# Routing of a mixture of experts: per batch with sorted rows, or in two groups with sorted cards and gathered rows

## What was changed

Nothing is routed in the loop. C1 ends a batch with a copy of its logits into SBUF (`logits`), and its normalised rows are stored in token order in DRAM (`rows_dram`). Batches 0 to 11 are routed together in the iterations 16 and 17 and batches 12 to 15 in the last one, by the same arithmetic on wider tiles (24 and 8 tiles of 128 tokens at once), with a scan for the ranks. Only a card of two words, token and gate, is scattered to its sorted place. SyncE loads 40 and later 31 card tiles into SBUF. GpSimd gathers the rows of each tile by the tokens on its cards and scatters the results by the same tokens. The tiles of the first plan are 40 (52 before), and 10 tiles are interleaved with the last batch (8 before). The order strings are changed to suit.

```diff
-N_SURE = ((2 * (B - 1) * S - E * (P - 1)) // P) // 2 * 2
+GROUPS = ((0, B - 4), (B - 4, B))
+N_SURE = ((2 * GROUPS[0][1] * S - E * (P - 1)) // P) // 2 * 2
...
-N_DRAIN = 8
-N_EARLY = 8
+N_DRAIN = 10
...
+                        after(sp, t, "norm", n, 2)
+                        sp.dma_start(rows_dram[bass.ds(n * S, S), :].rearrange("(t p) c -> p t c", p=P), t["h6"][:, :, :]) \
+                          .then_inc(t["sem"]["rows_out"], 16)
...
+            def load_cards(i):
+
+                lo, n = ((0, N_SURE), (N_SURE, N_LATE))[i]
+                with sp.Fori(lo, lo + n) as j:
+                    row = sp.value_load(plan[0:1, 1, bass.ds(j, 1)], min_val=0, max_val=E * CAP)
+                    sp.dma_start(cards[:, bass.ds(j, 1)].rearrange("p o c -> p (o c)"), cards_dram[bass.ds(row, P), :]) \
+                      .then_inc(cards_in[i], 16)
...
-                        after(pool, t, "pos", n, 1)
-                        if isinstance(n, int) and n == B - 1:
-                            pool.wait_ge(padded, 16 * (E + 1))
-                            for j in (N_EARLY - 2, N_EARLY - 1):
-                                landed(pool, h_in, j, j % 2)
-                        carry(pool, t, 121)
-                        for e in range(2):
-                            for tile in range(TB):
-                                pool.indirect_dma_start(
-                                    hs_dram[:, :], bass.IndirectOffsetOnAxis(ap=t["posi"][:, e, tile:tile + 1], axis=0),
-                                    t["h6"][:, tile, :], None).then_inc(s["sorted"], 16)
...
+            def gather(j, q):
+
+                if j < N_SURE:
+                    pool.wait_ge(cards_in[0], 16 * N_SURE)
+                else:
+                    pool.wait_ge(cards_in[1], 16 * N_LATE)
+                if j >= 2:
+                    pool.wait_ge(hT_ps, j - 1)
+                rows = GROUPS[0][1] * S if j < N_SURE else B * S + P
+                pool.indirect_dma_start(hin[:, q], None, rows_dram[0:rows, :],
+                                        bass.IndirectOffsetOnAxis(ap=cards[:, j, 0:1], axis=0)).then_inc(h_in[q], 16)
...
             def scatter(j, q):
 
-                pool.wait_ge(to_sb, j + 1)
                 pool.wait_ge(e_y_sb, j + 1)
...
+            def scatter_cards(i):
+
+                n = N_CARDS[i] // 2
+                pool.wait_ge(placed, i + 1)
+                for tile in range(n):
+                    for k in range(2):
+                        pool.indirect_dma_start(cards_dram[:, :], bass.IndirectOffsetOnAxis(ap=card_at[:, k, tile:tile + 1], axis=0),
+                                                card[:, tile, k, :], None).then_inc(carded, 16)
+                    yield
...
-            with pool.Fori(0, (NJ - 1 - N_DRAIN) // 2) as i:
-                scatter(2 * i + N_DRAIN, 0)
-                scatter(2 * i + N_DRAIN + 1, 1)
-            scatter(NJ - 1, 0)
+            after(pool, tC1, "rows_out", B, 0)
+            for j in range(N_DRAIN, NJ):
+                if j + 2 < NJ:
+                    gather(j + 2, j % 2)
+                scatter(j, j % 2)
...
-            def load(j, q):
-
-                if isinstance(j, int) and j == N_EARLY:
-                    after(act, tC1, "sorted", B, 0)
-
-                row = act.value_load(plan[0:1, 1, bass.ds(j, 1)], min_val=0, max_val=E * CAP)
-                act.dma_start(hin[:, q], hs_dram[bass.ds(row, P), :]).then_inc(h_in[q], 16)
-
-            def rows_sb(j, q, load_next=True):
+            def rows_sb(j, q):
...
-                if load_next:
-                    act.wait_ge(gate_sb, j + 1)
-                    load(j + 2, q)
...
-                        yield from route(t, n, step)
+                        after(dve, t, "r_ps", n, 1)
+                        dve.tensor_copy(logits[:, bass.ds(n, 1)].rearrange("p o c -> p (o c)"), t["ps"][:, 1, 0:TB * E]) \
+                           .then_inc(s["logits"], 1)
+                        yield
...
-            def row_gate(j, q):
...
-            def targets(j, q):
...
+ROUTE = {
+    16: {
+        "SP": "ddD",
+        "Pool": "ddbdbccbrrdrbrrrrDrCrr",
```

More of the change, by code:

```diff
@@ L132 @@
               st_ps=1, st_sb=1, o_ps=2, o_sb=2, oT_ps=1, oT=1, y_ps=1, x_out=1, step=4),
-    "C1": dict(_CROSS, mx=2, shift_p=2, r_ps=2, r_shift=1, r_exp=1, gates=1, pos=1, sorted=2 * TB * 16,
-               stored=16, step=36),
+    "C1": dict(_CROSS, mx=2, shift_p=2, r_ps=1, logits=1, rows_out=16, stored=16, step=6),
 }
@@ L147, in mega_kernel @@
         cv_dram = nc.dram_tensor("values_of_context", [2, B * SC, D], F32).ap()
-        hs_dram = nc.dram_tensor("sorted_rows", [E * CAP + P, ROW], F32).ap()
+        rows_dram = nc.dram_tensor("rows", [B * S + P, D], F32).ap()
+        cards_dram = nc.dram_tensor("sorted_cards", [E * CAP + P, 2], I32).ap()
         tab = sb("tab", [P, TAB_W])
@@ L201, in build_layers @@
         tA, tC0, tL, tC1 = (T[n] for n in STREAMS)
-        tC1["h6"] = sb("h6_C1", [P, TB, ROW])
-        tC1["posi"] = sb("posi_C1", [P, 2, TB], I32)
+        tC1["h6"] = sb("h6_C1", [P, TB, D])
+        logits = sb("logits", [P, B, TB * E])
+        NT = TB * max(hi - lo for lo, hi in GROUPS)
+        rk, hot0, hot1, chosen, place_a = (sb(n, [P, NT, E]) for n in ("rk", "hot0", "hot1", "chosen", "place"))
+        best = sb("best", [P, 3, NT])
+        card = sb("card", [P, NT, 2, 2], I32)
+        card_at = sb("card_at", [P, 2, NT], I32)
+        cards = sb("cards", [P, NJ, 2], I32)
         tC0["x_in"], tL["x_in"], tC1["x_in"] = tA["x_out"], tC0["x_out"], tL["x_out"]
@@ L233, in build_layers @@
         e8 = at_home("e8", [P, 8, E])
[L234 to L237, removed]
+        hin = at_home("hin", [P, 2, D])
+        hT = at_home("hT", [P, 2, KD, P])
+        th = at_home("th", [P, 2, FF])
+        inner = at_home("inner", [P, 2, FF])
+        y = at_home("y", [P, 2, D])
+        innerT = at_home("innerT", [P, 2, NC, P])
+        ticks = at_home("ticks", [P, 2])
+        pads = sb("pads", [P, 2], I32)
+        gate = cards[:, :, 1].bitcast(F32)
         gu = ps[:, 0:4].rearrange("p (q g) n -> p q g n", g=2)
@@ L253, in build_layers @@
         e_y_ps, e_y_sb = sem("e_y_ps"), sem("e_y_sb")
-        mine_done, gate_sb = sem("mine_done"), sem("gate_sb")
-        to_sb = sem("to_sb")
+        route_step, route_shift, route_exp, route_ps = (sem(n) for n in ("route_step", "route_shift", "route_exp", "route_ps"))
+        gates, placed = sem("gates"), sem("placed")
+        carded = sem("carded")
+        cards_in = [sem(f"cards_in{i}") for i in range(2)]
         ticked = sem("ticked")
@@ L258, in build_layers @@
         out_stored = sem("out_stored")
-        PLAN_SURE, PLAN_LATE = 18, 18
-        PAD_ROWS = 3 * P
-        N_PADS = 2
+        PLAN_SURE, PLAN_LATE = 17, 18
+        N_PADS = 3
+        N_CARDS = [2 * TB * (hi - lo) for lo, hi in GROUPS]
         LAST = B - 1 + max(LAG.values())
@@ L319, in carry, with run @@
             eng.tensor_tensor(t["small"][:, col:col + 1], table("row"), table("row"), ALU.add)
-        def run(eng, engine, stages, it, context, tiles, late):
+        def run(eng, engine, stages, it, context, route, tiles, late):
             programs = {}
@@ L325, in run @@
                 programs["x"] = context
+            if isinstance(it, int) and it in ROUTE:
+                programs["r"] = route
             if isinstance(it, int) and it == LAST:
@@ L332, in run @@
                         programs[turn.upper() if head else turn] = stages[name](n, head)
-            for turn in (FILL[it] if isinstance(it, int) and it in FILL else DRAIN if isinstance(it, int) and it == LAST else ORDER)[engine]:
+            for turn in (FILL[it] if isinstance(it, int) and it in FILL else ROUTE[it] if isinstance(it, int) and it in ROUTE
+                         else DRAIN if isinstance(it, int) and it == LAST else ORDER)[engine]:
                 if turn in programs:
@@ L348, in iterate @@
                     between[it]()
-                run(eng, engine, stages, it, context, tiles, late)
+                run(eng, engine, stages, it, context, route, tiles, late)
         programs = ctx.enter_context(ExitStack())
@@ L467, in other_weights, with last_cards @@
                     load_weights(e)
[L468 to L475, removed]
                 for e in range(E // 2, E):
                     announce(e)
+            def last_cards():
+                sp.wait_ge(pads_ready, N_PADS)
+                sp.wait_ge(carded, 16 * sum(N_CARDS))
+                for e in range(E + 1):
+                    row = E * CAP if e == E else sp.value_load(row_now[0:1, e:e + 1], min_val=0, max_val=E * CAP)
+                    sp.dma_start(cards_dram[bass.ds(row, P), :], pads[:, :]).then_inc(padded, 16)
+                sp.wait_ge(plan_step, PLAN_SURE + PLAN_LATE)
+                sp.wait_ge(padded, 16 * (E + 1))
+                load_cards(1)
             def none():
@@ L604, in scatter @@
```

(218 more changed lines are left out.)

117 lines of the change are left out of this document (18 added, 99 removed).

## What the kernel has to compute

```python
x = x + _L0_attn_ref(_layernorm(x), ...)
x = x + _L0_xattn_ref(_layernorm(x), ctx_1024, ctx_1024, mask, ...)
x = x + _L0_ffn_ref(_layernorm(x), ...)
x = x + _L1_attn_ref(_layernorm(x), ...)
x = x + _L1_xattn_ref(_layernorm(x), ctx_1024, ctx_1024, ...)
x = x + _L1_ffn_ref(_layernorm(x), router_w, w13, w2)

def _L1_ffn_ref(x, router_w, w13, w2):
    logits = jnp.einsum('bsh,eh->bse', x, router_w)
    probs = jax.nn.softmax(logits, axis=-1)
    weights, indices = jax.lax.top_k(probs, 2)
    weights = weights / (weights.sum(axis=-1, keepdims=True) + 1e-06)
    gate, up = jnp.split(jnp.einsum('bsh,ehi->bsei', x, w13), 2, axis=-1)
    y = jnp.einsum('bsei,eih->bseh', jax.nn.silu(gate) * up, w2)
    y_sel = jnp.take_along_axis(y, indices[..., None], axis=2)
    return (y_sel * weights[..., None]).sum(axis=2)
```

## Where the time went without the edit

| | |
|---|---|
| time, median of 3 runs | 1881.69 us (1878.84 to 1882.23) |
| profiled execution, its own time | 1880.68 us |
| its span | 1878.8 us |
| TensorE busy | 1627.8 us (87%) |
| VectorE, ScalarE, GpSimd busy | 1016.7, 771.9, 548.2 us |
| mean granted clock of TensorE | 0.92 |

### One profiled run, no edit

The page is one execution under the profiler, slowest core; times in us unless marked ns, Lnnn a source line. Parts: engine busy times, 40 slices in busy tenths (PEclk is TensorE's granted clock), DMA queues, the critical chain, the costliest instruction groups (busy, mean ns, idle before and its releaser), DMA issues. The chain is left out here.

```text
span 1878.8 us, 32851 instructions
## 1 busy us (share of the span) xinstructions
PE 1627.8 (87%) x9842; PEld 1237.3 (66%) x9843; DVE 1016.7 (54%) x2911; ACT 771.9 (41%) x1786; POOL 548.2 (29%) x839
## 2 busy tenths in 40 slices
PE   3778898988989989889898898987869999999995
PEld 3656676866768768677686776855545556665563
DVE  1145576766767667685676866755354333333331
ACT  2334364463644636446265363533313233333331
POOL 2012224133242332422424324232112322222222
PEclk9878898999989999999899998988669999999998
DMA  5310111111101111011111111130061222222224
GB/s 172 81 34 17 20 22 23 27 31 29 22 21 29 27 29 22 21 40 16 29 22 26 35 15 30 26 147 21 8 224 35 51 42 45 44 43 42 45 45 109
DMA packets 201768, 82.96 MB, mean 44 GB/s; under 512 B 158212, under 2 KB 196596, under 8 KB 199924
## 3 DMA queue, kind: packets, MB, share of 16 engines
q1 hardware_dynamic: 173248, 49.96, 11.7%
q0 software_dynamic: 13296, 17.83, 5.5%
q10 hardware_dynamic: 15172, 14.50, 2.7%
HBM read 47.64 MB, written 38.80 MB: 46 GB/s over the span
## 5 line engine op out<-in xcount | busy, mean ns | idle before, releaser
L1239 PE MATMUL ps<-w_experts,hT 128*128 x568 | 263.4, 606 | 5.3 <-issue 2.6
L561 POOL TENSOR_TENSOR s_C<-s_C,small_C 128x616 f32<-128x616 f32 x64 | 84.7, 1324 | 413.1 <-DVE small_C L1438 413.1
L1239 PEld LDWEIGHTS ps<-w_experts,hT 128*128 128x128 f32 x568 | 103.2, 192 | 115.5 <-issue 115.3
L1710 DVE SCALAR_TENSOR_TENSOR th<-th,ps 128x512 f32<-128x512 f32 x71 | 48.8, 688 | 208.0 <-ACT th L839 208.0
L1036 PEld LDWEIGHTS ps<-vmain_C,pT_C 128*128 128x128 f32 x1024 | 132.8, 198 | 26.5 <-ACT pT_C L721 16.0
L1036 PE MATMUL ps<-vmain_C,pT_C 128*128 128x34 f32 x1024 | 136.3, 279 | 11.6 <-ACT pT_C L721 11.5
L1260 PE MATMUL ps<-w_experts,innerT 128*128 x568 | 136.1, 383 | 1.3 <-ACT innerT L853 0.8
L713 ACT ACTIVATE s_C<-s_C 128x512 f32<-128x512 f32 x128 | 80.9, 632 | 112.7 <-DVE s_C L1442 49.9
L606 POOL DMA_INDIRECT sum_scratch<-y,to x71 | 110.5, 1556 | 35.7 <-issue 35.7
L1260 PEld LDWEIGHTS ps<-w_experts,innerT 128*128 128x128 f32 x568 | 103.5, 192 | 13.6 <-issue 2.2
L1433 DVE TENSOR_TENSOR s_C<-ps,tab 128x616 f32<-128x616 f32 x32 | 25.6, 800 | 157.9 <-PE ps L1021 156.4
(11 more groups left out here) (270 smaller groups left out, 3749.7 us busy)
## 6 DMA issues: line engine op xcount, KB each, us to landing
hin<-sorted_rows ACTq DMA_DIRECT2D x71, 130.0 KB, 2.1
w_experts<-in_w SPq DMA_DIRECT2D x8, 1024.0 KB, 10.5
vw_A<-v_scratch SPq DMA_DIRECT2D x256, 22.0 KB, 1.8
w<-in_proj SPq DMA_DIRECT2D x4, 1024.0 KB, 8.6
x_A<-in_x SPq DMA_DIRECT2D x16, 256.0 KB, 3.0
v_scratch<-v_A SPq DMA_DIRECT2D x16, 256.0 KB, 2.2
kbd_C<-keys_of_context SPq DMA_DIRECT2D x256, 9.6 KB, 1.6
sum_scratch<-x_out_C SPq DMA_DIRECT2D x16, 256.0 KB, 2.2
```

Source lines behind the costliest of these rows:

```text
L561: pool.tensor_tensor(t["s"][:, u % 2], t["s"][:, u % 2], mx.unsqueeze(2).broadcast_to([P, HH, SC]), ALU.subtract).then_inc(s["shift_p"], 1)
L1239: last = pe.matmul(gu[:, q, g], hT[:, q, k], w13(e, k, g), start=(k == 0), stop=(k == KD - 1))
L1710: dve.scalar_tensor_tensor(th[:, q], th[:, q], 1.0, gu[:, q, 0], ALU.add, ALU.mult).then_inc(gated_done, 1)
```

## Measured

The kernel now needs 16.9% more time.

| | before | after |
|---|---|---|
| time, median | 1880.26 us (4 runs, 1878.01 to 1882.23) | 2194.7 us (4 runs, 2192.9 to 2206.33) |
| ratio | | 1.1686, 95% interval 1.1643 to 1.1729 |
| TensorE busy | 1627.8 us | 1694.9 us |
| mean granted clock | 0.92 | 0.881 |
| first and last tile's `th` | 1413.0 and 1850.4 us | 1456.5 and 2164.4 us |

The account below looks back on a forecast made before the run. The prediction took TensorE's chain of products in the tile stage to set the end, lengthened by a gather-scatter loop: 1882 + 183 (tiles) - 50 (loop) - 25 (drain) = 1990 us, range 1920 to 2065.

Parts of the forecast that it names:

- this chain: 61 tiles behind the drain: gather(m+3) waits behind scatter(m), which waits for y(m); a loop per tile, +183 us.
- The size of the tile: Tile stage behind the drain: the loop from scatter through gather, down and y sums to 9.0 us against 6.02.
- left the clock to the range: Tile stage: a gap of 3 us in each tile may lower the clock, counted only in the range.
- The other terms: Tile loop: gather landing 2.6 us after its start, landing to down 0.65, to y's start 0.6, y to scatter 1.42.
- The loop, forecast at 50 us less: Batch loop: without routing most of TensorE's 48.5 us wait for h_C goes, about -50 us including its clock cost.
- The drain, forecast at 25 us less: Drain: earlier-routed batches let tiles fill idle TensorE, despite 48 card scatters and 40 card loads ahead; about -25 us, estimated.
- The 70 tiles behind the first were forecast at 183 us more: Tile stage: 3.0 us more for each of the 61 tiles behind the drain, +183 us.

## Afterwards

### Why the prediction was wrong

**The main cause.** The change is slower because GpSimd gathers the rows of tile j+2 behind the scatter of tile j-1, and that scatter waits for a result of TensorE. The chain scatter, gather, transposes of the gathered rows, down (the product with the second weights), y (its eviction) closes once per tile and takes 10.2 us where a tile took 6.02. With the gather issued one place earlier, and nothing else changed, the kernel took 1952.1 us in place of 2194.7: 243 us less, where the whole loss is 314 us. Two further delays cost 146 us (the load of x issued behind the context loads 110, the 40 card loads ahead of the first gather 36), and without all three the change gains some 75 us. The prediction had this chain right, in direction and mechanism; what it had too small or wrong is told below.

**The size of the tile, 1.2 us short.** The prediction summed this chain to 9.0 us with down at 1.89 us, the duration at the full clock, and left the clock to the range. In the kernel after, TensorE sits idle for 2.0 us in every tile before the transposes, the granted clock of the stage is 0.83, a mix of its two levels of 1.2 and 2.4 GHz, and down takes 3.42 us, so 1.5 us more. It was the gap that did it: with products put into the gap, down took 1.89 us again at a clock of 0.97, and the kernel took 2151.7 us although it did more work. This agrees with the Trainium skill, TensorE: Matmul & The Clock Gate, section "What's actually happening": "the default state is throttled, and activity releases the throttle."

The other terms missed by less, and partly against each other. From the start of a gather to the transposes it was 2.9 us (2.6 forecast), from there to down 0.9 to 1.0 (0.65 forecast, a figure that none of the lines it was summed from shows). From the end of down to y it was 0.2 (0.6 forecast, read where y was released by the landing of a scatter and not by down), and from y's start to the scatter's 0.9 (1.42 forecast). Over 61 tiles the miss of 1.2 us is about 73 us.

**The loop, forecast at 50 us less, measured as a little more.** The step was that with the routing gone TensorE's wait for h_C (48.5 us in 11 iterations, 4.4 each) goes. These long waits did go, though 29.1 us in 31 short ones were left, but the iteration grew from 77.5 to 78.6 us. The prediction read the change of the routing and not the change of the order strings in the same diff: in SyncE's string the load of the next x had moved behind 14 context loads. It was issued at 1089.12 us, though the add that is the last to read x's buffer had started at 1079.86, and TensorE waited 82.1 us in 11 iterations for h_A. With that load put back ahead, the iteration was 69.3 us and the kernel took 2085.2 us, 110 less. So the term itself was undersized too: this loop without the routing saves 8.2 us per iteration, where 4.4 was read from one wait. How much of it is due to the routing and how much to the new strings of the other engines, no run separates. From 300 to 1000 us the clock was 1.00, against 0.94 before.

**The drain, forecast at 25 us less, measured as a new wait.** The prediction named the 40 card loads ahead of the first tile but let tiles win 25 us net. It did not ask what else stands behind those loads. GpSimd's order is fixed: its first gather waits for all 40 cards, the softmax step of the last batch stands behind it, and TensorE stood still for 53.6 us, with VectorE and ScalarE. With only 12 cards loaded ahead of that gather the wait was 13.5 us and the kernel took 2158.5 us, 36 less.

**The sum.** The first tile was forecast about 75 us earlier (50 and 25) and came 43.5 us later, a miss of about 119 us. Of the 43.5 us, 13.1 had come by the last iteration of the loop (its store started at 1141.4 us in place of 1128.3) and 30.4 came after it, where the wait of 53.6 us lies; without this wait the drain would by subtraction have won about 23 us, an estimate and close to the 25 forecast. The 70 tiles behind the first were forecast at 183 us more and took 270.5 more, a miss of 87.5, of which the 61 tiles behind the drain are about 73. Together that is the 205 us between 1990 and 2194.7.

**What the idea is worth.** With the three delays taken out together (gather one place earlier, 12 cards first, x loaded first) the kernel took 1803.3 us against 1878.1 before, ratio 0.9605 (0.9585 to 0.9624). The single savings of 243, 36 and 110 us add up to 389 us, and 2194.7 - 389 = 1806. So grouped routing with cards is 4% faster than the kernel before; the measured loss lies in three orders of issue. What is left open is what the gather order inside the drain costs, which no run changed. In the kernel with the three edits TensorE still waited 18.9 us for gathers, in 9 waits, and the first ten scatters lie 8.5 to 13.9 us apart, where those of the tiles that run alone lie 5.8 and 6.3 us apart.

### What to carry to other kernels

When a transfer moves to another engine's queue, write down what stands ahead of it there and what that waits for; if it leads back to the consumer of the transfer, the loop closes once per tile and is the new period. Here both transfers belong on GpSimd: the Trainium skill, DMA: Bandwidth & Descriptors, section "SWDGE vs HWDGE vs iDMA", assigns a transfer that accumulates or is irregular to it. In every run with the change GpSimd issued both, 71 of each, and none tried another engine. So their order was what could be chosen, and choosing it was worth 243 us. Read every order string and queue order in a diff as carefully as its arithmetic, and price a chain that leaves TensorE idle in every tile also with products at the lower clock level.

### What the runs showed of the hardware

- With TensorE idle for about 2 us in each tile of 10.2 us, the granted clock of the stage was 0.83 and the eight products behind the gap took nearly twice as long (3.42 against 1.89 us). With the gap filled the clock was 0.97, and they took 1.89 us.
- A load of 128 cards of 8 bytes with an address read from SBUF cost SyncE 1.43 to 1.45 us per turn of its loop, one after the other: 58.1 us for 40. The DMA instruction itself is 0.35 us of a turn and the read of the address 0.27; the rest goes to register work, the branch and the time between them. The Trainium skill, DMA: Bandwidth & Descriptors, section "Issuing engines are not separate DMA queues", says of the time on the sequencer to initiate a DMA that it is "usually small relative to the DMA itself". The instruction alone agrees, 0.35 us against 1.7 us from issue to landing. A whole turn was nearly as long as the transfer, and 40 of them set the start of the tiles.
- A gather of 128 rows of 1 KB took GpSimd 1.0 us, and TensorE's transposes started 2.9 us after the start of the gather. The estimate had been 2.6 us, the median landing of the scatters of whole rows in the kernel before.
